# LoRA sums in fp32 over a narrow gate matrix, with B's sums turned through DRAM

### What does this kernel compute?

```python
# x: (32, 32, 512); two blocks, each with a residual
x = x + attention(cond(x, style))        # cond: four modulated convolutions
h = cond2(x, style)                      # the same chain with other weights
# feed-forward with LoRA on h, seen as b = 8 groups of 128 tokens of 512 (the kernel's g)
base  = h @ kernel + bias                            # 512 x 512
A_eff = einsum('bn,nri->bri', gate, lora_A)          # 16 experts, rank 32
B_eff = einsum('bn,nor->bor', gate, lora_B)
delta = (h A_eff^T) B_eff^T + (h A_shared^T) B_shared^T
x = x + base + delta
```

### What does the change do?

The gate matrix now has rows (expert, one of eight rank blocks) and columns (rank block, group): 128 x 64, an eighth of it filled, instead of 128 x 4 x 256. A's sums (LA) are 16 fp32 products of 64 columns and B's (LB) four of 512 columns; the split into high and low parts is gone, and with it ScalarE's, GpSimd's and VectorE's work on it. LB is placed before block 1's first transposes, LA behind PV.7, and the gate step GA before XE.0. B's sums come out with the wrong rows: they go to DRAM (512 KB) and are read back (four transfers of 128 KB) in the order that Y needs, on SyncE's queue. With the shared matrices, of which B's is now written once for each pair of groups (2 x 256 KB in place of 4 x 64 KB), this stands ahead of group 5's store instead of group 6's. ScalarE's copies of B rows in step AX are gone. LoRA's loads are five transfers instead of two. Apart from that, V.2 is put before SC.2.

```diff
...
@@ -311,15 +307,15 @@
...
-        order += of(0, "SC.2 OUT.0 V.2 PV.1 EX.2 NT.2 TR.4 TR.5 OUT.1 SC.3 V.3 PV.2 EX.3 NT.3 QK.4 QE.4 OUT.2 AP.6 FX.6")
-        order += of(0, "SC.4 PV.3 EX.4 NT.4 V.4 TR.6 TR.7 OUT.3 SC.5 V.5 PV.4 EX.5 NT.5") + of(1, "XE.0")
+        order += of(0, "V.2 SC.2 OUT.0 PV.1 EX.2 NT.2 TR.4 TR.5 OUT.1 SC.3 V.3 PV.2 EX.3 NT.3 QK.4 QE.4 OUT.2 AP.6 FX.6")
+        order += of(0, "SC.4 PV.3 EX.4 NT.4 V.4 TR.6 TR.7 OUT.3 SC.5 V.5 PV.4 EX.5 NT.5") + of(1, "GA.0 XE.0")
         order += of(0, "QK.6 QE.6 OUT.4") + of(1, "E1.0") + of(0, "SC.6") + of(1, "E2.0") + of(0, "PV.5 EX.6 V.6") + of(1, "E3.0")
-        order += of(0, "NT.6 OUT.5 V.7") + of(1, "E4.0") + of(0, "SC.7") + of(1, "AP.0 FX.0") + of(0, "PV.6 EX.7") + of(1, "LH.0")
-        order += of(0, "NT.7") + of(1, "TR.0 TR.1") + of(0, "OUT.6") + of(1, "AP.2 GA.0 FX.2 LL.0") + of(0, "PV.7")
-        order += of(1, "KH.0") + of(0, "OUT.7") + of(1, "KL.0 XE.1 LORA.0 LORA.1 LORA.2 LORA.3 AX.0 Y.0 TR.2 TR.3 Y.1 E1.4")
+        order += of(0, "NT.6 OUT.5 V.7") + of(1, "E4.0") + of(0, "SC.7") + of(1, "AP.0 FX.0") + of(0, "PV.6 EX.7 NT.7")
+        order += of(1, "LB.0 TR.0 TR.1") + of(0, "OUT.6") + of(1, "AP.2 FX.2") + of(0, "PV.7") + of(1, "LA.0")
+        order += of(1, "KH.0") + of(0, "OUT.7") + of(1, "KL.0 XE.1 AX.0 Y.0 TR.2 TR.3 Y.1 E1.4")
         order += of(1, "AX.2 E2.4 Y.2 E3.4 AP.4 E4.4 FX.4 Y.3 TR.4 TR.5 AP.6 FX.6 AX.4 Y.4 TR.6 TR.7 Y.5 AX.6 Y.6 Y.7")
+                    "LB": 2, "LA": 2, "QK": 4, "V": 1, "SC": 2, "PV": 1, "OUT": 1, "AX": 1, "Y": 1}
@@ -446,12 +443,21 @@
                                  ).then_inc(ends_in, 16)
             def shared_weights():
-                sp.wait_ge(la_split, 1)
+                done(sp, ("V", 0, G - 1))
                 sp.dma_start(aT[:, :, G, :], lora_asT).then_inc(shared_in, 16)
                 done(sp, ("SC", 0, G - 1))
-                for i in range(4):
-                    rows_ = slice(64 * (i % 2) + 32, 64 * (i % 2) + 64)
-                    sp.dma_start(bT[rows_, i // 2, :], lora_bsT).then_inc(shared_in, 16)
+                for i in range(2):
+                    sp.dma_start(bT[64 * i + 32:64 * i + 64], lora_bsT.unsqueeze(1).broadcast_to((RANK, HG, L))).then_inc(b_shared, 16)
+            def turn_sums():
+                sp.wait_ge(b_sums, 2)
+                sp.dma_start(sums, bsum[:, :, :]).then_inc(sums_out, 16)
+                sp.wait_ge(sums_out, 16)
+                of_group = sums.rearrange("(n s i) a l -> i a n s l", s=HG, i=2)
+                for i in range(2):
+                    for k in range(2):
+                        sp.dma_start(bT[64 * i + 16 * k:64 * i + 16 * k + 16], of_group[i, k]).then_inc(sums_in, 16)
             sp.dma_start(chs[:, :], chain_s[0]).then_inc(chs_in[0], 16)
             sp.dma_start(cwb[0][:, :], chain_w[0][:, W_B:W_FV]).then_inc(cwb_in[0], 16)
@@ -477,7 +483,8 @@
                          allow_slow_non_contiguous=True).then_inc(wide_in, 16)
             sp.dma_start(row[:, :], b_out.partition_broadcast(128)).then_inc(wide_in, 16)
             first_input(3)
-            sp.dma_start(gsm[:, :, :], gates).then_inc(gate_in, 16)
+            for t in range(4):
+                sp.dma_start(gsm[32 * t:32 * t + 32, :], gates[0:128:4, t, :]).then_inc(gate_in, 16)
             for g in range(G):
                 sp.dma_start(xres[:, g, :], x[GB * g:GB * g + GB].rearrange("b c l -> (b c) l")).then_inc(x_in[g], 16)
                 if g == 1:
@@ -485,8 +492,10 @@
             for g in range(4, G):
                 first_input(g)
             for g in range(G):
+                if g == 5:
+                    shared_weights()
+                    turn_sums()
                 if g == 6:
-                    shared_weights()
                     sp.wait_ge(x_biased, G)
                     sp.dma_start(row[:, :], ffn_b.partition_broadcast(128)).then_inc(bf_in, 16)
                 second_input(g)
@@ -642,25 +651,25 @@
                     last = nc.tensor.transpose(a[:, 128 * s:128 * s + 128], o_t[:, m % 2, :].rearrange("p (m s) -> p s m", s=PH)[:, s, :], ident)
                 last.then_inc(acc_ready, 1)
-            def lora(step, i):
-                a = take(pe, step)
-                parts = [(t, x_, y_) for t in range(4) for x_, y_ in ((0, 0), (0, 1), (1, 0))]
-                if i == 0:
-                    pe.wait_ge(lprep, 1)
-                    pe.wait_ge(la_split, 1)
-                if i == 2:
-                    pe.wait_ge(lb_split, 1)
-                if i < 2:
-                    for half_ in range(2):
-                        for n_, (t, x_, y_) in enumerate(parts):
-                            last = mm(a[:, 256 * half_:256 * half_ + 256], la[x_][:, t, 2 * i + half_, :],
-                                      gm[y_][:, t].rearrange("p g r -> p (g r)"), start=n_ == 0, stop=n_ == len(parts) - 1)
-                else:
-                    h = i - 2
-                    for n_, (t, x_, y_) in enumerate(parts):
-                        last = mm(a, gm[y_][:, t, 4 * h:4 * h + 4, :].rearrange("p g r -> p (g r)"), lb[x_][:, t, :],
-                                  start=n_ == 0, stop=n_ == len(parts) - 1)
-                last.then_inc(acc_ready, 1)
+            def gated_b(step):
+                a = [take(pe, step, i) for i in range(2)]
+                pe.wait_ge(gm_ready, 1)
+                pe.wait_ge(lora_in, 80)
+                for i in range(2):
+                    for j in range(2):
+                        last = mm(a[i][64 * j:64 * j + 64, :], gm[:, :, :].rearrange("p q g -> p (q g)"), lb[:, 2 * i + j, :],
+                                  start=True, stop=True, tile_position=(0, 64 * j))
+                last.then_inc(acc_ready, 2)
+            def gated_a(step):
+                a = [take(pe, step, i) for i in range(2)]
+                for s in range(PH):
+                    for k in range(4):
+                        col = 256 * (s % 2) + 64 * k
+                        last = mm(a[s // 2][:, col:col + 64], la[:, k, :, s], gm[:, :, :].rearrange("p q g -> p (q g)"),
+                                  start=True, stop=True)
+                last.then_inc(acc_ready, 2)
             def split_products(out_, moving, stationary, last=True, keys=False):
@@ -732,8 +741,8 @@
             def low_rank(step, g):
                 a = take(pe, step)
                 if g == 0:
-                    pe.wait_ge(lprep, 5)
-                    pe.wait_ge(shared_in, 80)
+                    pe.wait_ge(a_sums, 2)
+                    pe.wait_ge(shared_in, 16)
                 pe.wait_ge(c_high, nth(1, g + 1) + 1)
                 for s in range(PH):
                     for i, (gi, tokens) in enumerate(((g, g), (G, g), (g + 1, g + 1), (G, g + 1))):
@@ -745,13 +754,14 @@
                 a = take(pe, step)
                 if g == 0:
                     pe.wait_ge(k_split, 1)
+                    pe.wait_ge(b_shared, 32)
+                    pe.wait_ge(sums_in, 64)
                 m = nth(1, g)
                 pe.wait_ge(c_low, m + 1)
                 split_products(a, (kH, kL), (cH[:, m % NSLOT], cL[:, m % NSLOT]), last=False)
-                pe.wait_ge(bt_ready, g // 2 + 1)
                 pe.wait_ge(ax_ready, g // 2 + 1)
                 rows_, slot = slice(64 * (g % 2), 64 * (g % 2) + 64), g // 2 % 2
-                mm(a, axT[rows_, slot, :], bT[rows_, slot, :], start=False, stop=True, tile_position=(64 * (g % 2), 0),
+                mm(a, axT[rows_, slot, :], bT[rows_, g // 2, :], start=False, stop=True, tile_position=(64 * (g % 2), 0),
                    skip_group_check=True).then_inc(acc_ready, 1)
             for step in order:
...
@@ -876,8 +882,11 @@
                         last = af(v2[:, g % 2, e, :].rearrange("p (n e d) -> p e n d", e=2, d=HD)[:, e], a[:, e], ACT.Copy)
                     last.then_inc(v_ready, 1)
                     if g == G - 1:
-                        nc.scalar.dma_start(la_nat[:, :, :], lora_a.rearrange("(t n) r l -> (n r) t l", n=4)).then_inc(lora_in, 16)
-                        nc.scalar.dma_start(lbT[:, :, :], lora_bT).then_inc(lora_in, 16)
+                        of_expert = lora_bT.rearrange("(n k) t l -> t n k l", k=4)
+                        for t in range(4):
+                            nc.scalar.dma_start(lb[32 * t:32 * t + 32], of_expert[t]).then_inc(lora_in, 16)
+                        nc.scalar.dma_start(la[:, :, :, :].rearrange("p k m s -> p (k m s)"),
+                                            lora_a.rearrange("n (q k) l -> (n q) (k l)", k=4)).then_inc(lora_in, 16)
                 elif kind == "PV":
                     a = filled(act, step)
                     if g >= 2:
@@ -889,8 +898,9 @@
                 elif kind == "KH":
                     act.wait_ge(kff_in, 16)
                     af(kH[:, :, :], kff[:, :, :], ACT.Copy).then_inc(k_high, 1)
-                elif kind == "LH":
-                    lora_high()
+                elif kind == "LB":
```

(82 more changed lines are left out.)

### What did one profiled run look like?

The page is one execution under the profiler, slowest core; times in us unless marked ns, Lnnn a source line. Parts: engine busy times, 40 slices in busy tenths (PEclk is TensorE's granted clock), DMA queues, the critical chain, the costliest instruction groups (busy, mean ns, idle before and its releaser), DMA issues.

```text
span 299.0 us, 5838 instructions
## 1 busy us (share of the span) xinstructions
PE 271.4 (91%) x2376; PEld 174.6 (58%) x2376; DVE 205.8 (69%) x351; ACT 83.6 (28%) x154; POOL 126.9 (42%) x113
## 2 busy tenths in 40 slices
PE   2489999999899979999999899799886989999995
PEld 2335369724529837589375796664433966743763
DVE  0878998526789898898568987889899312633121
ACT  4004520423042132224133241301971024004520
POOL 0950054940397639106469057950093008600000
PEclk9999999999999979999999999999999899999999
DMA  7999999989005000610076000007976860135011
GB/s 269 195 226 388 351 216 223 346 181 204 22 25 118 0 2 2 176 38 0 2 169 150 38 2 2 0 2 284 254 196 147 202 128 35 37 97 117 33 40 70
DMA packets 21835, 37.29 MB, mean 125 GB/s; under 512 B 7345, under 2 KB 7345, under 8 KB 21425
## 3 DMA queue, kind: packets, MB, share of 16 engines
q1 hardware_dynamic: 20848, 33.19, 43.7%
q10 hardware_dynamic: 960, 3.74, 3.5%
HBM read 32.72 MB, written 4.19 MB: 123 GB/s over the span
## 4 chain that ended last, share of the span: by engine, by line
PE 62%; DVE 26%; issue 6%; ACT 3%; DMA 1%; DVEq 0%; ACTq 0%
PE acc L672 21%; PE acc L624 7%; PE acc L729 6%; DVE pblk L1240 6%; PE acc L522 3%; DVE S L1218 3%; PE acc L754 3%; PE acc L543 3%; PE acc L656 2%; DVE S L1225 2%; PE acc L630 2%; DVE stat L1217 2%; PE acc L642 2%; PE acc L661 2%; DVE S L1213 2%
## 5 line engine op out<-in xcount | busy, mean ns | idle before, releaser
L996 POOL TENSOR_TENSOR km<-kT,const 128x1024 f32<-128x1024 f32 x32 | 65.0, 2030 | 34.4 <-ACT kT L815 17.4
L1240 DVE STREAM_TRANSPOSE pblk<-S 32x512 f32<-32x512 f32 x64 | 45.0, 703 | 1.2
L672 PE MATMUL acc<-cH,wH 128*128 128x256 f32 x128 | 36.6, 286 | 0.5 <-DVE cL L1203 0.5
L672 PE MATMUL acc<-cL,wH 128*128 128x256 f32 x128 | 36.2, 283 | 0.0
L672 PE MATMUL acc<-cH,wL 128*128 128x256 f32 x128 | 36.2, 283 | 0.0
L729 PE MATMUL acc<-woT,oT 128*128 128x512 f32 x64 | 30.1, 614 | 1.5 <-ACT oT L887 1.5
L672 PEld LDWEIGHTS acc<-cH,wH 128*128 128x128 f32 x128 | 24.5, 192 | 1.4 <-DVE cL L1203 1.0
L672 PEld LDWEIGHTS acc<-cL,wH 128*128 128x128 f32 x128 | 24.6, 192 | 0.0
L672 PEld LDWEIGHTS acc<-cH,wL 128*128 128x128 f32 x128 | 24.5, 192 | 0.0
L844 ACT ACTIVATE o_t<-acc,beta,d4c 128x512 f32<-128x512 f32 x16 | 11.6, 774 | 35.9 <-PE acc L630 23.3
L729 PEld LDWEIGHTS acc<-woT,oT 128*128 128x128 f32 x64 | 12.0, 197 | 14.8 <-issue 14.5
(11 more groups left out here) (190 smaller groups left out, 565.4 us busy)
## 6 DMA issues: line engine op xcount, KB each, us to landing
xim<-in_x SPq DMA_DIRECT2D x32, 256.0 KB, 9.9
xim<-scratch SPq DMA_DIRECT2D x32, 256.0 KB, 4.5
wqkvT<-in_w_qkvT SPq DMA_DIRECT2D x4, 768.0 KB, 15.1
xres<-in_x SPq DMA_DIRECT2D x8, 256.0 KB, 14.6
scratch<-xres SPq DMA_DIRECT2D x8, 256.0 KB, 5.0
out<-yout SPq DMA_DIRECT2D x8, 256.0 KB, 2.0
cwb<-in_chain_w SPq DMA_DIRECT2D x2, 800.0 KB, 15.1
woT<-in_w_outT SPq DMA_DIRECT2D x1, 1024.0 KB, 14.6
```

Of the source, the lines that this page charges most:

```text
L672: product = mm(out_, stationary[x_][:, s], moved, start=n_ == 0, stop=last and n_ == 3 * PH - 1, skip_group_check=not last)
L996: tt(km[:, t], kT[:, t, place(g), :].unsqueeze(1).broadcast_to((128, 8, 128)), mask, ALU.mult).then_inc(km_ready[t], 1)
L1240: last = v.transpose(pblk[q, half_, :, 32 * b:32 * b + 32], S[q, g % 2, 512 * half_:512 * half_ + 512].rearrange("p (h k) -> p h k", k=C))
```

### How fast was the old version?

| | |
|---|---|
| time, median of 3 | 301.47 us (300.41 to 303.7) |
| the profiled execution | 300.82 us, span 299.0 us |
| TensorE busy | 271.4 us (91%) |
| VectorE busy | 205.8 us (69%) |
| GpSimd busy | 126.9 us (42%) |
| ScalarE busy | 83.6 us (28%) |
| chain that ended last | TensorE 62%, VectorE 26%, issue 6%, ScalarE 3%, DMA 1% |
| first feed-forward product (Y.0, L672) starts | 245.22 us |
| TensorE idle before the scores' products (L701) | 3.1 us, of which 2.3 us until ScalarE's qT |

### What was predicted before the run?

TensorE set the pace where the change acts, but the DMA queue was expected to delay the end columns: 1.8 us plus some 3 us gave +5, taken as +3 for overlap; 304.5 us, range 296 to 309, slower 0.43.

### Did it help?

New time over old: 1.042, so slower.

The changed kernel takes 313.66 us (median; 312.36 to 316.75) against 301.08 us before: a ratio of 1.042, with a 95% interval of 1.032 to 1.052. It is slower, as forecast, but by about four times the 3 us of the forecast. The profiled execution took 312.36 us, with a span of 310.5 us against 299.0.

The account below looks back on a forecast made before the run.

Parts of the forecast that it names:

- 5.5 us of slack: End columns on GpSimd: scaled by 248.7 us, while the product on them (L557) comes only at 254.19 us.
- some 3 us for the step behind it: After L557: the next step waits some 3 us more for VectorE's delayed residual, two low parts and another sum.
- the 1.25 MB that took 8.4 us: SyncE's DMA queue: 1 MB load and 256 KB store took 8.4 us before; the same amount now precedes group 5's store.
- the end of the scaling: GpSimd's end columns: moved to 257 by the trip, less 1.2 for the swap: 256 us; L557 starts 1.8 us later.
- an overlap: DMA trip of B's sums: some of it will overlap, so +5 us was taken as +3.
- the gain of two swapped attention steps: Third group's steps: the swap fills a 2.3 us gap and frees ScalarE about 1.2 us sooner, passed on by VectorE's chain.
- +5 us: Whole kernel, before overlap: L557 1.8 us later, and the next step waiting some 3 us more.
- TensorE's ten microseconds: First feed-forward product, 245.2 us before: ten or eleven microseconds earlier through smaller LoRA sums, though no gain expected at the end.
- A's sums, put at 4 us: LoRA sums on TensorE: A's at 4 us and B's at 2 us, much of it where TensorE waits today.

Follow-up runs that it names:

- e2: Kernel before plus a same-size DRAM trip ahead of group 5's store: 308.44 us, ratio 1.022. Not E2.4, the kernel step that is the product behind the residual.

### Why was the prediction right in its cause and wrong in its size?

**The main cause.** The change sends B's sums through DRAM, 512 KB out and 512 KB back, ahead of a store on which the rest of the kernel's input depends. The end columns (the outer columns of groups 4 to 7) are read after the last of those stores, and GpSimd's scaling of them ends at 260.40 us instead of 248.72; TensorE stands still for 7.1 us before the product that needs them. Without the trip, and with everything else of the change in place, the kernel takes 303.22 us instead of 313.66 (the kernel before, beside it, 302.07); with the trip alone added to the kernel before it takes 308.44 us, 1.022 (1.015 to 1.029) times as long. That was the mechanism of the prediction: VectorE and TensorE wait for the end columns behind a DMA queue.

**The slack.** The prediction gave that queue 5.5 us of slack, up to the first product on the end columns, and then added some 3 us for the step behind it (E2.4), which also waits for VectorE's work on the residual. The runs give one number for both. Wherever TensorE had to wait, in six of the eight kernels measured, E2.4 started 4.4 to 4.5 us after the scaling ended. In the kernel before it was 255.74 - 248.72 = 7.0 us, so the slack that counts was 2.6 us.

**Bytes, wait and queue.** From group 4's load to group 5's it is 9.9 us without the trip, 15.0 with its bytes but without the wait between out and in (309.74 us in all), and 19.0 with both: about 5 us for the bytes and 4 for the wait, as far as single profiled executions, not all from one session, can be subtracted. The same bytes with their wait, added to the kernel before, lengthened that stretch by only 5.5 us (8.4 to 13.9), so the prices hold for this kernel alone. With the trip on ScalarE's queue (309.86 us) that stretch is 10.3 us, but the next store takes 8.7 us to land, where it takes 6.0 without the trip, and the scaling still ends at 257.1 us. This was read in an execution of 310.05 us; another of the four took 304.61 us and left no trace, so what another queue saves stays open. The Trainium skill, "DMA: Bandwidth & Descriptors", section "Issuing engines are not separate DMA queues", says that transfers issued from different engines run on the same 16 DMA engines and interleave; this run agrees, with those 8.7 us. The prediction priced the trip by the 1.25 MB that took 8.4 us in the trace before, and here that came close.

**Where the size went wrong.** The forecast was 304.5 us, 3 us more than before, with a range up to 309; the span grew by 11.5 us. Three terms of the sum failed: the end of the scaling came 4.4 us later than forecast, 2 us were taken off for an overlap, and the slower clock after the wait, 2.4 us, was not in the sum. The prediction put the end of the scaling at 256 us; it was 260.4. Of the 4.4 us, 2.5 come from a store that I had left as it was: group 4's takes 10.2 us to land instead of 7.7. Another 1.2 us are the gain of two swapped attention steps (V.2 ahead of SC.2), which I had counted all the way through. It did come where forecast: VectorE's low part for the next key projection starts at 128.00 instead of 129.15 us. But the output projection OUT.5 took 5.40 us instead of 3.70, under a granted clock of 0.90 instead of 1.00 in the stretch 195 to 211 us, and group 3's load was issued at 209.09 us, later than the 208.53 before. That this loss belongs to the change is not shown. With the trip alone added, or with fewer LoRA products, TensorE's work up to OUT.5 is that of the kernel before, and OUT.5 took 5.40 us there too; in the four variants of the changed kernel it took 3.70.

The rest is the trip: 10.6 us more between the two loads, of which 1.5 come back by the end of the scaling, since the shared matrices no longer stand in the next stretch; 9.1 us net instead of 8.4.

**The terms that were missing.** From its own terms the prediction came to +5 us and then took off 2 for overlap, which no row had shown. No overlap came: E2.4 starts at 264.85 instead of 255.74 us, +9.1. After it the kernel needs 45.65 us instead of 43.26, another 2.4, which the prediction did not have at all: after its wait TensorE runs at half clock, 0.50 from 258 to 270 us, and the twelve products of the step Y.2 take 4.76 us instead of 2.99. Without the trip, where TensorE does not wait, the kernel needs 43.3 us after E2.4, as before. 9.1 + 2.4 are the 11.5 us by which the span grew.

**TensorE's ten microseconds.** The prediction had the first feed-forward product ten or eleven microseconds earlier, since the smaller LoRA sums leave TensorE less to do. It was 0.8. The old sums and the wait in front of them had taken 12.9 + 2.6 us. In their place TensorE waits 3.3 us for LoRA's loads at the early place of B's sums, spends 2.5 us there, and reaches the last attention products at 226.8 instead of 220.8 us; A's sums, put at 4 us, take 7.5; the output projection behind them takes 5.2 instead of 3.7; and then it waits 2.0 us for VectorE's low part of the feed-forward weights. The granted clock was 0.79 between 228 and 244 us, where it had been 0.89.

**And it would not have mattered much.** With a twelfth of the LoRA products in the otherwise unchanged kernel before, TensorE reached the feed-forward 3.7 us earlier (about 11 us of products were gone, but it then waited 4.5 us for VectorE's copies of the sums), and the time was 302.69 us beside 301.43: no gain. The scaling ended at 249.7 us, one residual and VectorE's queue later E2.4 started at 254.2, 1.6 us earlier than before, and the group of products behind it, 4.30 us instead of 2.99 and in part at half clock, took most of that back. With B's sums moved late in the kernel without the trip TensorE was also 3.7 us earlier, and the time 305.11 us, beside 303.22 in another session without the move. So the old kernel was held by TensorE and, 2.6 us behind it, by this queue, though TensorE was busy for 91% of the span. The Trainium skill, "Perfetto Trace Analysis", section "Identifying the Most-Contended Engine", advises to optimize the most contended engine first, and warns that matmul busy time does not tell how close TensorE is to its peak. This case shows something else, which the busy shares do not: nothing was gained from some 11 us of products taken from the busiest engine, because another chain ended 2.6 us behind it.

**What stays open.** How the ten microseconds divide between bytes and wait rests on single executions, and why the same trip lengthened the stretch from group 4's load to group 5's by 9.1 us in the changed kernel (19.0 against 9.9) and by 5.5 us in the kernel before is not shown. LoRA's loads are five transfers now instead of two, and group 4's store lands later in every run that has the five (10.2 to 12.2 us, against 7.7 to 9.1 with two), but they were not changed by themselves, so that they delay it is not shown.

### What carries over to other kernels?

Before work is taken off the busiest engine, look for the wait that would end last without it: here VectorE's 6.1 us for a residual behind the end columns named it, and its slack of 2.6 us was the budget of the whole change. Measure the slack at the step that joins the two chains (here E2.4), not at the first product that needs the late data. A trip through DRAM is paid in the bytes and the wait that stand before the next needed store; moving it to another queue was not shown to hide them. When a sum of named terms is on the table, do not take off an overlap that no row shows; add instead what the clock costs after a new wait, here 2.4 us.

### What did the runs show of the hardware that was not expected?

The granted clock fell to half while TensorE showed no gap. The windows of the changed kernel around A's sums (columns: stretch, its length, then busy time and instructions of TensorE, its weight loads, VectorE, ScalarE and GpSimd, granted clock, DMA share, GB/s):

```profile
230.00:232.00 2.00, 2.00 (x11) 2.00 (x10) 0.00 (x0) 1.73 (x1) 0.00 (x0) 1.00 0.73 257
232.00:234.00 2.00, 2.00 (x10) 2.00 (x10) 0.00 (x0) 0.00 (x0) 0.00 (x0) 0.62 0.00 0
234.00:236.00 2.00, 2.00 (x11) 2.00 (x10) 0.00 (x0) 0.00 (x0) 0.00 (x0) 0.50 0.30 86
236.00:238.00 2.00, 2.00 (x5) 0.97 (x5) 1.42 (x4) 0.00 (x0) 0.00 (x0) 0.50 1.00 156
```

In these windows the products of 64 columns with their weight loads fill TensorE's rows, and the clock goes from 2.4 to 1.2 GHz in their midst. It did so in all five profiled executions that have these products, in the one with B's sums late too (1.00 at 228 to 230 us, 0.50 at 232 to 234). A's 16 products, 32 instructions in the profile, take 7.5 us, about 0.24 us an instruction, and their pace does not change as the clock halves (11, 10 and 11 of them in successive windows). So a sum with few columns was cheap neither in time nor for the products behind it, which began at half clock: the output projection took 5.2 us instead of 3.7.

LoRA's loads landed later as five transfers than as two, at the same 2 MB: the last landed 12.1 us after the first was issued (201.92 to 214.05 us) instead of 8.0 (201.35 to 209.4). The feed-forward weights behind them took 10.1 us instead of 7.6. The order of the two matrices changed with the split, so the split alone is not shown to be the reason.
